# Layer-norm sums on ScalarE, and every load ahead of the transposes, in a gated cross-attention and block-quantized MLP kernel

## The chip, the cores and the metric

The kernel runs on one NeuronCore of one Trainium2 chip. The metric is the device time of one execution in microseconds (us). The core's engines run at the same time, each through its own list of instructions, in order: TensorE (PE, matrix products; PEld loads its weights), VectorE (DVE), ScalarE (ACT), GpSimd (POOL) and SyncE (SP, which only issues transfers here). They wait for each other by semaphores. Transfers (DMA) are issued from the lists of SP, ScalarE and GpSimd.

## What is computed

For x of 4 batches x 1024 tokens x 256, and a context of 4 x 154 x 256:

```python
x = x + tanh(g_xattn) * attention(layernorm(x), ctx)     # 16 heads of 16, Wq Wk Wv Wo with biases
x = x + tanh(g_ffn) * ffn(layernorm(x))
# attention's mask: query i sees context j only if i >= j - 154 + 1024
# ffn: block_quant(x) @ block_quant(w_fc).T + b_fc; gelu; block_quant(h) @ block_quant(w_proj).T + b_proj
# block_quant: blocks of 32 share the exponent of their largest value; 3 bits of mantissa
```

For all but the last 154 tokens of a batch the mask blocks every context position, the softmax is then uniform, and the attention is the same row for all of them: the mean of the values, projected.

## The kernel before

The 4 MB of x are 32 tiles of 128 tokens (8 for each batch), worked in 9 slots of 2 or 4 tiles (`SLOTS`). For a tile without attention, x1 is x plus one row `res_mean` of its batch, which GpSimd adds in place in `xin` by an accumulating transfer (`add_means`). The last two tiles of each batch need the real attention: `norm_rows`, `turn_rows`, `project_q`, `project_k`, `project_v`, five blocks of `scores`, `exp_scores`, `scale_probs`, transposes of the probabilities, `weigh_values`, `project_attention`, and at the end `att_residual` on VectorE, which adds the result to `xin`.

The layer norm of the second half, for each slot s: VectorE takes `bn_stats` of each tile (`stats_x`, L841) and `bn_aggr` (`aggregate_x`, L846); GpSimd adds eps (L342) and takes the power -1/2 (`rstd_x`, L344); VectorE makes `shift` (`shift_x`, L852); ScalarE writes the normalised tiles (`norm_x`, L669). VectorE then quantizes them (`x_max`, `x_power`, `x_inverse`, `x_round`, `x_scale`), SP transposes them by a transfer (`turn_x`), and TensorE multiplies (`fc`, L524 for the bias and L526). ScalarE takes the gelu (L679), VectorE quantizes h (`h_max` L898, `h_power`, `h_inverse`, `h_round` L916, `h_scale` L925), SP transposes it (`turn_h`), TensorE projects (`proj`, L540 and L543), and VectorE adds (`add_y`, L936) into `result`, which SP stores.

At the start the weights of the MLP are quantized by VectorE (`w_max`, `w_steps`, `w_round`, `w_scale`) and transposed by SP (`turn_w`, L249). The biases of the MLP are split into three bf16 parts by GpSimd and placed by six small transfers (`place_biases`).

The order of each engine is written out by hand as a list of calls at the end of its block; nothing reorders it. A call that waits holds everything behind it on its engine. SP's list mixes loads, transposes and stores in one queue. Buffers set further waits: five of h (`gelu(n)` waits for `h_round(n-5)`), four of hq, three of hqT.

## Time and profile before

| | |
|---|---|
| median of 3 runs | 223.76 us (223.33 to 226.68) |
| the profiled execution | 225.06 us, of which the span from first to last instruction is 223.3 |
| VectorE busy | 196.4 us, 88% of the span |
| TensorE busy | 177.8 us, 80% |
| ScalarE busy | 128.8 us, 58% |
| GpSimd busy | 35.9 us, 16% |
| granted TensorE clock, mean | 0.881 |
| read from HBM | 8.11 MB |

A busy time is the union of an engine's instructions, so overlapping ends are counted once. The bracket behind a row of a timeline says how long the engine had been idle ahead of it, and what ended that. Line numbers are those of the kernel before.

### The profile page before, as it was taken

To read this page: it belongs to the slowest core of one execution; us is meant where nothing else is said; L and a number is where in the kernel's file an instruction comes from. 1 tells how busy PE (TensorE), PEld (TensorE's weight loads), DVE (VectorE), ACT (ScalarE), POOL (GpSimd) and SP (SyncE) were. 2 spreads that over 40 slices of the span, in tenths; PEclk is the share of its full clock that TensorE was granted. 3 is DMA by queue.
4 is the path that set the end of the run, shared out by engine and by line. 5 is a ranking of instruction groups with operands and counts; after the bars stand their busy time and mean duration, and the time that the engine had idled before them with its cause. 6 is when DMAs were issued, how large, how long until landed. Compare 5 with 4: busy or idle time off the path is not lost.

```text
span 223.3 us, 3826 instructions
## 1 busy us (share of the span) xinstructions
PE 177.8 (80%) x1269; PEld 112.0 (50%) x1269; DVE 196.4 (88%) x447; ACT 128.8 (58%) x367; POOL 35.9 (16%) x65
## 2 busy tenths in 40 slices
PE   7544659987298999769999983999997899909743
PEld 2222457544164755546675562565666455505522
DVE  7459696899988999999998999995599999899981
ACT  2201355779999645669836969763398953511200
POOL 7073114243037000202004100000200000300000
PEclk9885556999679999958999999699999999976978
DMA  4994946986861955752330454270042455226673
GB/s 107 253 359 106 226 146 119 188 167 141 143 156 48 155 118 141 115 124 48 109 81 1 93 143 95 48 189 3 0 98 47 94 144 141 47 47 164 144 165 118
DMA packets 62223, 26.99 MB, mean 121 GB/s; under 512 B 48243, under 2 KB 61915, under 8 KB 62203
## 3 DMA queue, kind: packets, MB, share of 16 engines
q1 hardware_dynamic: 58026, 23.45, 43.5%
q0 software_dynamic: 3072, 3.02, 8.8%
q10 hardware_dynamic: 1104, 0.27, 0.5%
q8 instruction: 10, 0.16, 0.3%
q14 instruction: 11, 0.08, 0.1%
HBM read 8.11 MB, written 4.19 MB: 55 GB/s over the span
## 4 chain that ended last, share of the span: by engine, by line
DVE 34%; PE 28%; issue 12%; ACT 9%; DMA 7%; POOL 7%; SPq 2%; DVEq 0%; POOLq 0%; ACTq 0%
DVE h_amax L898 6%; PE fc_ps L526 5%; DVE hqi L916 5%; ACT probs L645 4%; DVE hq L925 4%; DMA proj_rest<-in_L_ffn_b_proj 4%; PE fc_ps L524 3%; PE upper L507 3%; DMA xin<-in_x 2%; DVE neg_max L804 2%; DVE probs L822 2%; DVE xqi L884 2%; POOL rstd L344 2%; PE y_ps L543 2%; PE lower L443 2%
## 5 line engine op out<-in xcount | busy, mean ns | idle before, releaser
L679 ACT ACTIVATE h<-fc_ps 128x512 f32<-128x512 f32 x64 | 38.2, 633 | 27.5 <-PE fc_ps L526 27.2
L543 PE MATMUL y_ps<-wprojT,hqT 128*128 128x256 bf16 x256 | 38.1, 299 | 7.7 <-DMA hqT<-hq 7.7
L916 DVE TENSOR_TENSOR hqi<-h,h_inv 128x1024 int16<-128x1024 f32 x32 | 39.1, 1222 | 0.0
L526 PE MATMUL fc_ps<-wfcT,xqT 128*128 128x512 bf16 x128 | 39.1, 386 | 0.0
L898 DVE TENSOR_REDUCE h_amax<-h 128x32 f32<-128x1024 f32 x32 | 39.0, 1218 | 0.0
L543 PEld LDWEIGHTS y_ps<-wprojT,hqT 128*128 128x128 bf16 x256 | 26.7, 106 | 15.5 <-DMA hqT<-hq 9.8
L524 PE MATMUL fc_ps<-bias,ones_b 96*128 96x512 bf16 x64 | 25.2, 393 | 3.2 <-ACT h L679 3.1
L925 DVE TENSOR_TENSOR hq<-hqi,h_pow 128x1024 bf16<-128x1024 int16 x32 | 22.1, 689 | 0.0
L342 POOL TENSOR_TENSOR ve<-mv,eps 128x4 f32<-128x4 f32 (+1 forms) x9 | 5.5, 611 | 101.6 <-DVE mv L846 101.6
L669 ACT ACTIVATE xn<-xin,shift,rstd 128x256 f32<-128x256 f32 x32 | 16.9, 609 | 5.3 <-DVE shift L852 5.3
L526 PEld LDWEIGHTS fc_ps<-wfcT,xqT 128*128 128x128 bf16 x128 | 12.8, 100 | 12.5 <-issue 1.1
L645 ACT ACTIVATE probs<-upper,neg_max 128x128 f32<-128x128 f32 (+2 forms) x48 | 14.7, 326 | 3.0 <-DVE neg_max L804 3.0
L540 PE MATMUL y_ps<-bias,ones_b 96*128 96x256 bf16 x32 | 9.7, 303 | 7.4 <-DVE result L936 7.3
L484 PE MATMUL lower<-ident_f,probs 128*128 128x128 f32 (+3 forms) x64 | 10.8, 310 | 5.8 <-DVE probs L822 5.8
L936 DVE SCALAR_TENSOR_TENSOR result<-y_ps,gate_y,xin 128x512 f32<-128x512 f32 x16 | 12.0, 753 | 3.1 <-PE y_ps L543 3.0
L352 POOL DMA_DIRECT2D xin<-res_mean x7 | 9.0, 1287 | 25.6 <-DMA xin<-in_x 23.7
L841 DVE BATCH_NORM_STATS2 bn<-xin 128x6 f32<-128x256 f32 x32 | 12.9, 420 | 0.0
L524 PEld LDWEIGHTS fc_ps<-bias,ones_b 96*128 96x128 bf16 x64 | 6.3, 99 | 10.5 <-ACT h L679 3.2
L484 PEld LDWEIGHTS lower<-ident_f,probs 128*128 128x128 f32 (+3 forms) x64 | 7.3, 124 | 8.5 <-DVE probs L822 6.4
L645 ACT ACTIVATE probs<-lower,neg_max 128x154 f32<-128x154 f32 (+1 forms) x32 | 11.2, 374 | 0.2 <-DVE neg_max L804 0.2
L656 ACT ACTIVATE probsT<-lower 128x416 f32<-128x416 f32 (+3 forms) x16 | 8.8, 548 | 3.6 <-PE lower L484 3.6
L635 ACT ACTIVATE qdiag<-lower,query_mask 128x320 f32<-128x320 f32 x16 | 7.1, 529 | 6.3 <-PE lower L444 6.3
(137 smaller groups left out, 340.2 us busy)
## 6 DMA issues: line engine op xcount, KB each, us to landing
xin<-in_x SPq DMA_DIRECT2D x8, 256.0 KB, 4.0
xin<-in_x SPq DMA_DIRECT2D x4, 512.0 KB, 4.8
xin<-res_mean POOLq DMA_DIRECT2D x4, 512.0 KB, 6.4
out<-result SPq DMA_DIRECT2D x8, 256.0 KB, 2.4
out<-result SPq DMA_DIRECT2D x4, 512.0 KB, 3.2
wfc_raw<-in_L_ffn_w_fc SPq DMA_DIRECT2D x2, 512.0 KB, 9.4
wproj_raw<-in_L_ffn_w_proj SPq DMA_DIRECT2D x2, 512.0 KB, 11.7
xin<-res_mean POOLq DMA_DIRECT2D x3, 256.0 KB, 4.5
```

The source lines that it names most:

```text
L484: last = tr(turned_ps[u][0:n, hg * P:(hg + 1) * P], probs[:, at:at + n], ident_f[:, :])
L524: mm(fc_ps[i][:, :], ones_b[:, :], bias3[:, i * HALF:(i + 1) * HALF], start=True, stop=False)
L526: last = mm(fc_ps[i][:, :], xqT[:, s % 2, KC * t + c, :], wfcT[:, 4 * i:4 * i + 4, c, :], start=False, stop=(c == KC - 1))
L543: last = mm(y, hqT[:, n % TBUF, c, :], wprojT[:, c, :], start=False, stop=(c == HC - 1))
L645: last = run(probs[:, at:at + keys], in_ps[:, m // 2, m % 2 * keys:(m % 2 + 1) * keys], ACT.Exp, bias=neg_max[:, b, rb, m:m + 1], accum_ou ...
L669: last = run(xn[:, s % 2, t, :].rearrange("p (n w k) -> p n k w", w=BLK, k=PAIR), xin[:, FIRST_TILE[s] + t, :].rearrange("p (n k w) -> p n ...
L679: run(h[:, n % HBUF, i * HALF:(i + 1) * HALF].rearrange("p (n w k) -> p n k w", w=BLK, k=PAIR), fc_ps[i][:, :].rearrange("p (n k w) -> p n ...
L841: nc.vector.bn_stats(bn[:, s % 2, n - FIRST_TILE[s], :], xin[:, n, :]).then_inc(bn_done[s % 2], 1)
L898: red(h_amax[:, n % HBUF, :].rearrange("p (n k) -> p n k", k=PAIR), h[:, n % HBUF, :].rearrange("p (n w k) -> p n k w", w=BLK, k=PAIR), AX ...
L916: tt(pairs(hqi[:, n % 2, :]), pairs(h[:, n % HBUF, :]), over_block(h_inv[:, n % HBUF, :]), ALU.mult)\
L925: tt(pairs(hq[:, n % QBUF, :]), pairs(hqi[:, n % 2, :]), over_block(h_pow[:, n % HBUF, :]), ALU.mult)\
L936: stt(out=result[:, s % 2, t:t + 2, :], in0=y_ps[p % 2][:, :, :], scalar=gate_y[:, 0:1], in1=xin[:, 2 * p:2 * p + 2, :], op0=ALU.mult, op1 ...
```

## The change

The first part concerns loads. On SP's queue all loads now stand ahead of the first transposing transfer; before, nine loads of x and that of Wq stood among the transposes. `bo` is loaded by SP as the third transfer, and the rows of the MLP's biases, `bq` and `place_biases` move to ScalarE's queue.

The second part concerns the layer norm. From slot 2 on its sums are taken by ScalarE: `sum_x` copies a tile and accumulates its sum, GpSimd makes the negative mean (`mean_x`), `square_x` squares the tile less its mean and accumulates, and GpSimd makes `ve`, `rstd` and `shift` (`rstd_late`). VectorE's `stats_x`, `aggregate_x` and `shift_x` remain for slots 0 and 1 only.

The third part concerns two biases. `bq` is added by ScalarE in `spread_q` (`bq_mask`), now in 8 pieces instead of 4, and `bo` by an accumulating transfer into `xin` (`add_bo`), instead of by products of a row of ones on TensorE. The lists of all engines are written anew.

```diff
+            def mean_x(s):
+                k = SIZE[s]
+                pool.wait_ge(sum_done[s % 2], of_parity(SIZE, s) - SIZE[s % 2])
...
+                nc.gpsimd.tensor_scalar(x_mean[:, s % 2, 0:k], x_sum[:, s % 2, 0:k], -1.0 / D, None, ALU.mult)\
+                    .then_inc(mean_x_done, 1)
+
+            def rstd_late(s):
...
+                nc.gpsimd.tensor_scalar(ve[:, s % 2, 0:k], x_square[:, s % 2, 0:k], 1.0 / D, EPS, ALU.mult, ALU.add)\
+                    .then_inc(ve_done, 1)
...
+                nc.gpsimd.tensor_tensor(rstd[:, s % 2, 0:k], ve[:, s % 2, 0:k], minus_half[:, 0:k], ALU.pow)\
+                    .then_inc(rstd_done, 1)
...
+                nc.gpsimd.tensor_tensor(shift[:, s % 2, 0:k], x_mean[:, s % 2, 0:k], rstd[:, s % 2, 0:k], ALU.mult)\
+                    .then_inc(shift_x_done, 1)
+            def add_bo(b):
+                pool.wait_ge(gbo_done, 1)
+                pool.wait_ge(rowsn_done, b + 1)
+                pool.dma_start(xin[:, ROWS_TILE[b]:ROWS_TILE[b] + 2, :], gated_bo[:, None, :].broadcast_to([P, 2, D]),
+                               accum_op=ALU.add).then_inc(bo_added[b], 16)
...
-                    last = mm(q_ps[:, c, :], bq_row[:, c * P:(c + 1) * P], ones_f[:, :], start=False, stop=True)
...
-                    mm(wo_ps[:, t, :], ones_f[:, 0:P], bo_rows[0:1, :], start=True, stop=False)
...
-                for j in range(4):
-                    last = run(qdiag[:, :, :, j, :], q_ps[:, :, :].rearrange("p c (n r) -> p c n r", r=32), ACT.Copy,
-                               scale=query_mask[:, j:j + 1])
+                for c in range(KC):
+                    for j in range(4):
+                        last = run(qdiag[:, c, :, j, :], q_ps[:, c, :].rearrange("p (n r) -> p n r", r=32), ACT.Identity,
+                                   bias=bq_mask[:, c, j:j + 1], scale=query_mask[:, j:j + 1])
...
+            def sum_x(n):
...
+                if needs_attention(n):
+                    act.wait_ge(resa_done, b + 1)
+                else:
+                    act.wait_ge(x1_in[g], 16)
...
+                run(xn[:, s % 2, t, :], xin[:, n, :], ACT.Copy, accum_out=x_sum[:, s % 2, t:t + 1]).then_inc(sum_done[s % 2], 1)
+
+            def square_x(n):
...
+                act.wait_ge(mean_x_done, s - 1)
...
+                run(xn[:, s % 2, t, :], xin[:, n, :], ACT.Square, bias=x_mean[:, s % 2, t:t + 1],
+                    accum_out=x_square[:, s % 2, t:t + 1]).then_inc(square_done[s % 2], 1)
...
             def att_residual(b):
-                dve.wait_ge(rowsn_done, b + 1)
+                dve.wait_ge(bo_added[b], 16)
```

SP's list, from the context of the other batches to the first transposes, before (`L216` loads x, `L231` a half of w_proj, `L240` and `L241` place the biases, `L249` transposes a weight, `L255` x):

```order
L224 DMA ctx<-in_ctx 26x3x256
L234 DMA wk_sb<-in_L_xattn_Wk 128x2x256
L240 DMA bias<-fc_parts 1x16x64
L241 DMA bias<-proj_parts 1x4x64
...
L216 DMA xin<-in_x 128x2x256
L249 DMA_TRANSPOSE wfcT<-hq 128x8x128 x2
L234 DMA wq_sb<-in_L_xattn_Wq 128x2x256
L216 DMA xin<-in_x 128x4x256
L255 DMA_TRANSPOSE xqT<-xq 128x4x128
```

and now:

```order
L243 DMA wk_sb<-in_L_xattn_Wk 128x2x256
L243 DMA wq_sb<-in_L_xattn_Wq 128x2x256
L240 DMA wproj_raw<-in_L_ffn_w_proj 128x1024
L222 DMA xin<-in_x 128x4x256
L222 DMA xin<-in_x 128x2x256 x3
L222 DMA xin<-in_x 128x4x256
L222 DMA xin<-in_x 128x2x256
L222 DMA xin<-in_x 128x4x256
L222 DMA xin<-in_x 128x2x256 x2
L251 DMA_TRANSPOSE wfcT<-hq 128x8x128 x2
L257 DMA_TRANSPOSE xqT<-xq 128x4x128
```

Nine more loads of x and that of Wq have moved ahead of the first weight's transpose, and the transposed x of slot 0 stands behind all of them.

ScalarE's list from the first gelu (`h<-fc_ps`) to the first exponentials (`probs,den`), before:

```order
L679 ACTIVATE h<-fc_ps 128x8x2x32 x2
L611 ACTIVATE v<-lower 128x8x2x16
L612 ACTIVATE v<-lower 26x8x2x16
L620 ACTIVATE rowsn<-xin,a_shift,a_rstd 128x256 x2
L679 ACTIVATE h<-fc_ps 128x8x2x32 x6
L669 ACTIVATE xn<-xin,shift,rstd 128x4x2x32 x4
L645 ACT_TABLE_LOAD
```

and now, from the second pair of `h<-fc_ps` (`L720` is `sum_x`, `L728` `square_x`, `L639` and `L646` copies of k and v):

```order
L749 ACTIVATE h<-fc_ps 128x8x2x32 x2
L655 ACTIVATE rowsn<-xin,a_shift,a_rstd 128x256 x2
L720 ACTIVATE xn,x_sum<-xin 128x256
L639 ACTIVATE kT<-lower,bk_sb 128x154 x2
L720 ACTIVATE xn,x_sum<-xin 128x256 x3
L646 ACTIVATE v<-lower 128x8x2x16
L647 ACTIVATE v<-lower 26x8x2x16
L720 ACTIVATE xn,x_sum<-xin 128x256 x2
L728 ACTIVATE xn,x_square<-xin,x_mean 128x256 x2
L749 ACTIVATE h<-fc_ps 128x8x2x32 x2
L728 ACTIVATE xn,x_square<-xin,x_mean 128x256
L720 ACTIVATE xn,x_sum<-xin 128x256
```

Sums and squares now stand between the gelus; the first square of slot 2 comes one sum after that slot's last.

VectorE's list around the first attention residual (`xin<-upper`), before (`bn<-xin` is `stats_x`):

```order
L898 TENSOR_REDUCE h_amax<-h 128x32
L916 TENSOR_TENSOR hqi<-h,h_inv 128x1024
L829 SCALAR_TENSOR_TENSOR xin<-upper,tanh_g,xin 128x512
L841 BN_STATS bn<-xin 128x6
```

and now:

```order
L978 TENSOR_REDUCE h_amax<-h 128x32
L996 TENSOR_TENSOR hqi<-h,h_inv 128x1024
L944 TENSOR_SCALAR h_pow<-h_amax 128x32
L996 TENSOR_TENSOR hqi<-h,h_inv 128x1024
L909 SCALAR_TENSOR_TENSOR xin<-upper,tanh_g,xin 128x512
L947 TENSOR_SCALAR h_inv<-h_pow 128x32
```

No statistics stand there any more, and the residual comes after `h_max(9)` where it came after `h_max(6)`.

## Rows read from the trace of the kernel before

**Rows 1.** Busy time by stretch; columns PE, PEld, DVE, ACT, POOL, clock, DMA share, GB/s

```profile
43.06:81.52 38.46, 31.34 (x245) 19.55 (x244) 36.61 (x97) 31.88 (x89) 12.12 (x14) 0.91 0.77 142
81.52:223.30 141.78, 118.08 (x931) 74.93 (x928) 129.01 (x276) 81.16 (x234) 8.71 (x11) 0.92 0.40 95
```

**Rows 2.** Waits of VectorE from 81.52 us on: total us, times, longest

```profile
DVE xin L829 <- PE upper L507: 3.5, 2, 3.3
DVE shift L852 <- POOL rstd L344: 3.1, 3, 1.4
```

**Rows 3.** VectorE in order of time: start, duration, line, operation, operands

```profile
147.74 0.70 DVE L925 TENSOR_TENSOR hq<-hqi,h_pow 128x1024 bf16<-128x1024 int16 x1
148.33 0.18 DVE L867 TENSOR_SCALAR h_inv<-h_pow 128x32 int16<-128x32 int16 x1
...
148.50 1.23 DVE L898 TENSOR_REDUCE h_amax<-h 128x32 f32<-128x1024 f32 x1
149.62 1.23 DVE L916 TENSOR_TENSOR hqi<-h,h_inv 128x1024 int16<-128x1024 f32 x1
```

**Rows 4.** VectorE in order of time, statistics of slot 5

```profile
118.12 0.42 DVE L841 BATCH_NORM_STATS2 bn<-xin 128x6 f32<-128x256 f32 x1
118.46 0.17 DVE L864 TENSOR_SCALAR h_pow<-h_amax 128x32 int16<-128x32 int16 x1
...
118.99 0.38 DVE L846 BATCH_NORM_AGGREGATE mv<-bn 128x2 f32<-128x6 f32 x4
```

**Rows 5.** In order of time: SP's transposes, the first fc, the first gelu's table

```profile
20.90 4.85 SPq L249 DMA_TRANSPOSE wfcT<-hq  x2
...
35.82 2.58 SPq L249 DMA_TRANSPOSE wprojT<-hq  x2
...
39.47 0.38 PE L524 MATMUL fc_ps<-bias,ones_b 96*128 96x512 bf16 x1
...
40.47 1.28 ACT L679 ACT_TABLE_LOAD   x1
```

**Rows 6.** Busy time by stretch of the start, and the bytes of the whole

```profile
0.00:17.50 17.50, 9.84 (x29) 4.40 (x29) 10.50 (x24) 2.68 (x8) 8.36 (x32) 0.88 0.78 240
7.50:17.50 10.00, 4.32 (x15) 2.47 (x15) 5.29 (x10) 1.39 (x7) 4.14 (x12) 0.79 0.99 321
22.50:27.50 5.00, 3.37 (x13) 2.59 (x13) 2.78 (x12) 2.20 (x10) 0.50 (x2) 0.50 1.19 228
...
HBM read 8.11 MB, written 4.19 MB: 55 GB/s over the span
```

**Rows 7.** ScalarE in order of time

```profile
8.38 0.28 ACT L587 ACTIVATE ctxT<-lower 128x154 f32<-128x154 f32 x1
...
64.85 2.11 ACT L669 ACTIVATE xn<-xin,shift,rstd 128x256 f32<-128x256 f32 x4
66.84 0.58 ACT L656 ACTIVATE probsT<-upper 128x512 f32<-128x512 f32 x1
67.31 1.13 ACT L679 ACTIVATE h<-fc_ps 128x512 f32<-128x512 f32 x2
68.31 0.60 ACT L656 ACTIVATE probsT<-lower 64x512 f32<-64x512 f32 x1
...
75.56 1.78 ACT L635 ACTIVATE qdiag<-lower,query_mask 128x320 f32<-128x320 f32 x4 [1.71 <-PE lower L444]
```

**Rows 8.** Groups by line: the bias products of TensorE; count, busy us, mean ns

```profile
L505 PE MATMUL upper<-bo_rows,ones_f 1*128 1x256 f32 x16 | 5.4, 420 | 0.0
L444 PE MATMUL lower<-ones_f,bq_row 1*128 1x160 f32 x16 | 4.6, 372 | 0.0
```

**Rows 9.** Groups by line on GpSimd, and its smaller accumulating transfers (KB, us to landing)

```profile
L344 POOL TENSOR_TENSOR rstd<-ve,minus_half 128x4 f32<-128x4 f32 x7 | 7.8, 1108 | 0.6
L342 POOL TENSOR_TENSOR ve<-mv,eps 128x4 f32<-128x4 f32 x7 | 4.2, 605 | 69.2 <-DVE mv L846 69.2
...
xin<-res_mean POOLq DMA_DIRECT2D x3, 256.0 KB, 4.5
```

More of the change, by code:

```diff
@@ L77, in build @@
     IDLE = 1
+    BLANKS = 5
+    IDLE = 0
     Y_AFTER, Y_SPLIT = 9, 0
@@ L698, in _ @@
-            copy_probsT(3, 2); copy_probsT(3, 3); gelu(23); copy_probsT(3, 4); gelu(24); copy_probsT(3, 5); gelu(25)
-            copy_attT(3); gelu(26); gelu(27); gelu(28); norm_x(8); gelu(29); gelu(30); gelu(31)
+            load_gates(); load_wv(); load_columns(); load_rows(); tanh_gates(); copy_ctxT(0); spread_mean(0)
+            scale_bq(); place_biases(); copy_ctxT(1); copy_ctxT(2); norm_x(0); copy_ctxT(3); spread_mean(1)
+            spread_mean(2); spread_mean(3); norm_rows(0); copy_rowsT(0); norm_x(1); gelu(0); spread_q(0); gelu(1)
@@ new lines, in _ @@
+            sum_x(14); gelu(7); copy_rowsT(1); copy_probsT(0, 5); gelu(8); norm_rows(2); copy_kT(1); sum_x(15)
+            spread_q(1); gelu(9); copy_attT(0); sum_x(16); sum_x(17); copy_v(1); square_x(14); square_x(15)
+            square_x(16); square_x(17); sum_x(18); gelu(10); norm_x(4); gelu(11); exp_scores(1, 0); sum_x(19)
+            exp_scores(1, 1); exp_scores(1, 2); copy_probsT(1, 0); exp_scores(1, 3); copy_probsT(1, 1)
+            exp_scores(1, 4); gelu(12); copy_probsT(1, 2); copy_probsT(1, 3); copy_probsT(1, 4); gelu(13)
@@ new lines, in _ @@
+            copy_probsT(1, 5); norm_rows(3); copy_rowsT(2); sum_x(22); sum_x(23); copy_attT(1); sum_x(24); sum_x(25)
+            spread_q(2); sum_x(20); sum_x(21); square_x(18); copy_v(2); square_x(19); copy_kT(2); square_x(20)
+            gelu(14); square_x(21); square_x(22); gelu(15); square_x(23); norm_x(5); gelu(16); exp_scores(2, 0)
+            square_x(24); exp_scores(2, 1); square_x(25); exp_scores(2, 2); sum_x(26); exp_scores(2, 3); sum_x(27)
+            exp_scores(2, 4); copy_probsT(2, 0); gelu(17); copy_probsT(2, 1); norm_x(6); gelu(18); copy_probsT(2, 2)
@@ new lines, in _ @@
+            copy_probsT(2, 3); gelu(19); copy_probsT(2, 4); copy_probsT(2, 5); gelu(20); copy_rowsT(3); copy_attT(2)
+            spread_q(3); copy_kT(3); sum_x(28); sum_x(29); copy_v(3); square_x(26); gelu(21); square_x(27)
+            square_x(28); square_x(29); gelu(22); norm_x(7); exp_scores(3, 0); exp_scores(3, 1); exp_scores(3, 2)
+            copy_probsT(3, 0); exp_scores(3, 3); copy_probsT(3, 1); exp_scores(3, 4); gelu(23); copy_probsT(3, 2)
+            copy_probsT(3, 3); copy_probsT(3, 4); gelu(24); copy_probsT(3, 5); gelu(25); copy_attT(3); gelu(26)
```

282 lines of the change are left out of this document (151 added, 131 removed).

## Prediction

> **What bounds the kernel now.** I read three views in this order. The busy time by stretch comes first: I cut the span at the first `h_max` (43.06) and at the first attention residual (81.52), and the reader is to see that VectorE is filled to 36.61 of 38.46 us in the middle stretch and to 129.01 of 141.78 us in the last one, while ScalarE is filled to 31.88 and 81.16 and TensorE to 31.34 and 118.08 [rows 1]. So from 43 us on VectorE is the bound; ScalarE has room in the last stretch, but only 6.6 us of it in the middle one. Before 43 us no engine is full; that stretch is a chain of loads, small products and transposes. Second, the waits of VectorE in the last stretch: the two that matter are 3.5 us for the attention projection and 3.1 us, in three pieces, for `rstd` from GpSimd [rows 2]. Third, single instructions in order of time, for what one instruction costs its engine. I count a step from its start to the start of the next one, since neighbours overlap: `h_max` 1.12, `h_scale` 0.59, a small power or inverse 0.08 [rows 3]; `bn_stats` 0.34, and four `bn_aggr` 0.38 with their tail [rows 4], of which I count 0.29. `h_round` has the shape and duration of `h_max` and gets 1.13.
>
> **The change, part by part.**
>
> *Start, to the first gelu.* Before, the transposes of the weights are issued at 20.90 us and `fc(0)` starts at 39.47 [rows 5]: it stands in TensorE's order behind `project_k(0)`, `project_mean(1)`, `project_q(0)` and `project_mean(2)`, and its first gelu starts when the table load of 40.47 to 41.75 is done. After, `fc(0)` follows `turn_rows(0)`, so it waits for the last of its inputs, the transposed `x` of slot 0, which now stands on SP's queue behind every load and two weight transposes. The loads read 8.11 MB [rows 6]. In the first 17.5 us 240 GB/s moved, that is 4.2 MB. The other 3.9 MB take 12.2 us at the 321 GB/s of 7.5 to 17.5 us, so they end at 29.7; at the 228 GB/s of 22.5 to 27.5 us, where transposes run among them, they take 17.1 us and end at 34.6 [rows 6]. Behind them come three transposes: about 1.3 us each where nothing is queued (2.58 for two), 2.4 us each where loads are (4.85 for two) [rows 5]: 3.9 to 7.2 us. So `fc(0)` starts between 33.6 and 41.8. I take 35, since nothing else is left on the queue by then. Its gelu starts some 1.0 us later (half of `fc(0)` and the hand-over; the table load runs meanwhile) and its two halves end at about 37; before they end at 42.9, 1.13 after the table load. VectorE gets `x_max(0)` no later than before, because `load_x(6)` no longer waits behind `place_biases` and `bo` comes third on SP's queue. `place_biases` now stands on ScalarE ahead of `copy_ctxT(1)`, six issues; before, ScalarE began that copy only when the context rows were in, so I cost it at nothing; if the split biases are late, everything behind it on ScalarE (the rest of the context, `norm_rows(0)`) is late by the same time. A gain of 5.9 us at this point, bounds -1 and 7.
>
> *To the first attention residual.* Here ScalarE gets most of the new work. Between the end of `gelu(0)` and `copy_attT(0)` its list now holds: 9 gelus at 1.02 (9.2), `spread_q` twice (6.6), `norm_rows` twice (2.0), 10 sums (3.7), 8 squares (3.7), `copy_kT` twice (1.2), `copy_v` (0.6), the five `exp` groups (6.3), `norm_x` twice (4.0), six `copy_probsT` (2.7), `copy_rowsT` (0.3): 40.3 us, and two table loads of 1.28 [rows 5], 42.9. Before, the same stretch held 23.1 and the two loads. The prices: four `norm_x` rows take 1.99 from start to start, a gelu of two halves 1.00, `copy_probsT` 0.47, four `spread_q` of before 1.78 with their tail, of which I count 1.65 [rows 7]; the rest are smaller groups of like shapes, the same before and after. A copy of 256 columns with its accumulator has no row: it lies between 0.28 (154 columns, accumulator, no operand column) and 0.50 (256 columns, bias and scale from columns), and the square, with one column, between the same two. I take 0.37 and 0.46, in proportion to columns and operands. The eight `spread_q` (160 columns, bias and scale) lie between 0.28 and 0.50 each, so 2.2 to 4.0; I take 3.3 against the 1.65 before. The removed bias products (16 of 0.37, 16 of 0.42 [rows 8]) shorten TensorE, which doesn't end this stretch.
>
> The Trainium skill (ScalarE: Activation LUTs, section What ACT_TABLE_LOAD costs) gives 186 ns plus 0.833 ns a column, 93 ns for each operand column, and an overlap of 93 ns: 0.31 for the sum and 0.40 for the square, estimates by that page; its figures leave out the accumulator's read, and by them the forecast would be 1.1 us lower.
>
> GpSimd now stands between sum and square (one operation) and between square and normalisation (three), 0.6 us each and 1.1 for the power [rows 9]: about 0.9 and 2.6 us with the hand-overs. What ScalarE has in its list between them covers most: for slots 2 and 3 about 1.2 us stay open, for slots 4 to 8 about 6.5 (1.4 before and 5.1 after the squares). Then come `copy_attT` 0.6, `project_attention` without bias 2.1, and the residual: 37 + 42.9 + 1.2 + 2.7 = 83.8, against 81.5 before. So the gain of the start is used up here, and ScalarE, not VectorE, sets this stretch: VectorE's list up to there holds 42.4 us from about 38 on, and would be done at 80.4.
>
> *From there to the end.* VectorE now comes to the residual with `h_max(9)` done, where it had `h_max(6)` before. Its list behind the residual differs by 14 `bn_stats` (4.8), the aggregations and shifts of slots 5 to 8 (1.3), `att_stats(3)` with what follows (0.8), 3 `h_max` and 3 `h_round` (6.8), 2 `h_scale` and some small ones (1.7), 2 `add_y` (1.3): 16.7 us less, 112.3 instead of 129.0. The 3.1 us of waiting for `rstd` [rows 2] go too, since `shift_x` is gone from slot 2 on. ScalarE's list there grows by 16 sums, 18 squares and two `spread_q` (17.5) less two gelus: about 97 us plus the 6.5 of open hand-overs, and TensorE's falls to about 107; both stay under VectorE's. I count 4 of the 6.5 us as late for VectorE, as its h tiles hide the others. 141.8 - 16.7 - 3.1 + 4 = 126.0.
>
> The four `add_bo` are transfers like the `add_means` of two tiles, which land 4.5 us after their issue [rows 9]; they have the time from `norm_rows` to the residual, tens of us, and are costed at nothing. Without that cover each would hold the residual for that landing, 18 us in all.
>
> *Sum:* 83.8 + 126.0 = 209.8 against a span of 223.3: 13.5 us less. The profiled execution took 225.06 in all, the median of the runs is 223.76, 0.6% below it; I take the gain off the median: 223.76 - 13.5 = 210.3, say 210.5.
>
> **Rivals.**
>
> *The transposes come late (chance 0.14).* Speaking for it: a transpose issued among loads took twice as long as one alone [rows 5]. At the late bound, 41.8, the 7 us reach the residual in full, ScalarE's list being full there: 217.5. Against it: by then no load is left to compete.
>
> The Trainium skill (DMA: Bandwidth & Descriptors, section Queues, rings and completion order) says that each DMA engine consumes descriptors in ring order; by that rule the transposes can't pass the loads, and the trace agrees as far as the 4.85 us for two goes; no run here shows it alone.
>
> *The hand-overs aren't covered (0.15).* ScalarE, GpSimd, ScalarE, GpSimd, ScalarE in turn for each slot, and VectorE's `x_max` behind it. Fully open for slots 4 to 8 it is 5 x 3.5 = 17.5 instead of the 4 counted: 224; half open 217 to 218. I put it at 221. For it: the square and `norm_x` follow their sums in ScalarE's order with few instructions between. Against: VectorE has several h tiles to do meanwhile.
>
> *Slower: ScalarE stands at a sum whose residual isn't done (0.09).* `sum_x(18)`, `sum_x(20)`, `sum_x(28)` and `sum_x(30)` wait for the attention residuals, and behind them in ScalarE's order stand the gelus, `copy_v` and `exp` of the next batch, on which TensorE and VectorE wait. One wait of VectorE for that projection was 3.3 us long [rows 2]. If ScalarE is held 5 us at each of the four, 20 us are added: 230. From 4.5 us each on the kernel is slower by over 2%. Against it: the lists place these sums behind other copies of ScalarE's.
>
> **How the numbers follow.** The forecast has 0.62, with 204 to 216 as its own range: bounds of the start, of sums and squares, and of the hand-overs. Faster or slower by 2% is what a measurement of this kernel can tell from no change: below 219.3, above 228.2. Faster: the forecast 0.62 and most of the late transposes, 0.12, 0.74. Within 2%: 0.02 of those and the hand-overs, 0.17. Slower: 0.09. The range 204 to 221 leaves out the slower case, half of the hand-overs' case and a little below.
>
> **What would show it.** In the changed kernel's trace: `fc(0)` at about 35 and the first residual at about 84 with `h_max(9)` done; ScalarE about 9 tenths busy between; sums at 0.37 and squares at 0.46 a step; no VectorE wait for `rstd` from slot 2 on; VectorE's busy time near 184 and ScalarE's near 157. Wrong if `fc(0)` starts after 40, if ScalarE idles before squares or `norm_x` for over 8 us in all, or if VectorE's idle time after the first residual is over 20 us.

## The result, and the profile after

The changed kernel takes 0.9872 of the time of the kernel before, 95% interval 0.9835 to 0.9909: 1.3% faster, where 6% had been forecast. The medians of all executions are 223.78 and 224.88 us; some executions were disturbed, and the ratio leaves those out. The profiled execution's span is 219.3 us against 223.3.

Busy time by stretch of the changed kernel, cut as in [rows 1] at the first `h_max` and the first attention residual (columns as there):

```profile
0.00:39.53 39.53, 23.39 (x67) 12.99 (x68) 30.30 (x80) 13.63 (x40) 16.27 (x41) 1.00 1.01 261
39.53:88.78 49.25, 41.77 (x304) 26.61 (x304) 43.80 (x88) 46.82 (x153) 13.26 (x18) 0.93 0.75 114
88.78:219.30 130.52, 105.96 (x868) 68.19 (x866) 113.48 (x222) 94.38 (x296) 12.74 (x20) 0.91 0.46 93
```

The first `h_max` comes 3.5 us earlier, the stretch up to the residual is 10.8 us longer than before, and the last one 11.3 us shorter. The reader is to see that VectorE, which filled 36.61 of 38.46 and 129.01 of 141.78 us before, now leaves 5.5 and 17.0 us empty, while ScalarE fills 46.82 of 49.25 us in the middle. The DMA share up to 39.5 us is 1.01, at 261 GB/s, and 0.75 in the middle.

The waits of VectorE behind the first residual (columns and stretch as in [rows 2]):

```profile
DVE h_amax L978 <- ACT h L749: 7.7, 4, 4.8
DVE result L1016 <- PE y_ps L566: 5.8, 2, 5.0
```

The waits for `rstd` and for the attention projection of [rows 2] are gone. In their place VectorE waits for gelus and for the MLP's second product. The rows of the start and the steps of ScalarE, for each engine in order of time:

```profile
24.85 7.07 SPq L251 DMA_TRANSPOSE wfcT<-hq  x2
31.96 1.54 SPq L257 DMA_TRANSPOSE xqT<-xq  x1
...
36.00 0.59 PE L547 MATMUL fc_ps<-bias,ones_b 96*128 96x512 bf16 x1 [5.49 <-DMA xqT<-xq]
36.38 1.06 PE L549 MATMUL fc_ps<-wfcT,xqT 128*128 128x512 bf16 x2
...
35.14 1.28 ACT L749 ACT_TABLE_LOAD   x1
38.76 0.63 ACT L749 ACTIVATE h<-fc_ps 128x512 f32<-128x512 f32 x1 [0.66 <-PE fc_ps L549]
40.95 3.12 ACT L678 ACTIVATE qdiag<-lower,bq_mask,query_mask 128x160 f32<-128x160 f32 x8 [1.56 <-PE lower L467]
...
48.57 0.40 ACT L720 ACTIVATE xn<-xin 128x256 f32<-128x256 f32 x1
48.97 0.40 ACT L720 ACTIVATE xn<-xin 128x256 f32<-128x256 f32 x1
...
50.37 0.49 ACT L728 ACTIVATE xn<-xin,x_mean 128x256 f32<-128x256 f32 x1
50.87 1.10 ACT L749 ACTIVATE h<-fc_ps 128x512 f32<-128x512 f32 x2
...
84.73 0.64 ACT L704 ACTIVATE attT<-upper,bv_sb 128x154 f32<-128x154 f32 x2
```

`fc(0)` starts at 36.00. The transposed `x` that it waits for is issued at 31.96, behind two weight transposes that took 3.5 us each to issue; TensorE is idle for 5.49 us until it lands. A sum takes 0.40 us from start to start (48.57 to 48.97), a square 0.50 (50.37 to 50.87), eight `spread_q` 2.98 (the next gelu starts at 43.93). Last, a piece of the chain that ends last (start us, us, what):

```profile
50.13 0.61 DVE hq L1005
...
50.76 9.06 DMA hqT<-hq
...
59.86 1.06 PE y_ps L566 x8
...
61.02 0.09 DVE result L1016
...
62.44 1.13 DVE x_amax L938
```

The transpose of h tile 1 lands 9.06 us after it could start. TensorE's `proj(1)` waits for it, VectorE's `add_y(0)` waits for that, and the probabilities of batch 0 stand behind `add_y(0)` in VectorE's list. The waits themselves are short here: TensorE is idle for 2.17 us ahead of `proj(1)`, and VectorE for 0.74 us ahead of `add_y(0)`.

### The profile page after: what moved, and what is told of

The parts are those of the page before. It is cut to its first block, busy times and chain, and to the rows that moved or that the text cites. A ratio compares the mean times of both kernels' runs of the same rounds, so it can differ in the third digit from the quotient of the medians.

```text
span 219.3 us, 3857 instructions
## 1 busy us (share of the span) xinstructions
PE 171.1 (78%) x1237; PEld 107.8 (49%) x1237; DVE 187.6 (86%) x388; ACT 154.8 (71%) x489; POOL 42.3 (19%) x78
## 4 chain that ended last, share of the span: by engine, by line
DVE 22%; issue 21%; DMA 14%; PE 14%; SPq 14%; ACT 10%; POOL 3%; POOLq 0%; DVEq 0%; ACTq 0%
DMA hqT<-hq 13%; SPq L222 7%; PE y_ps L566 5%; DVE h_amax L978 4%; DVE hq L1005 4%; ACT h L749 3%; SPq L251 3%; DVE hqi L996 3%; PE fc_ps L549 3%; ACT qdiag L678 3%; DVE neg_max L884 3%; DMA xqT<-xq 2%; PE fc_ps L547 2%; DVE probs L902 2%; DVE xqi L964 1%
## 5 line engine op out<-in xcount | busy, mean ns | idle before, releaser
L749 ACT ACTIVATE h<-fc_ps 128x512 f32<-128x512 f32 x64 | 37.4, 629 | 11.0 <-PE fc_ps L549 10.4
L549 PE MATMUL fc_ps<-wfcT,xqT 128*128 128x512 bf16 x128 | 40.4, 398 | 0.0
L566 PEld LDWEIGHTS y_ps<-wprojT,hqT 128*128 128x128 bf16 x256 | 26.0, 105 | 23.2 <-DMA hqT<-hq 18.3
L547 PE MATMUL fc_ps<-bias,ones_b 96*128 96x512 bf16 x64 | 25.9, 404 | 6.9 <-DMA xqT<-xq 6.1
L339 POOL TENSOR_SCALAR x_mean<-x_sum 128x4 f32<-128x4 f32 (+1 forms) x7 | 4.4, 632 | 55.1 <-ACT xn L720 55.1
L728 ACT ACTIVATE xn<-xin,x_mean 128x256 f32<-128x256 f32 x26 | 13.2, 509 | 2.3 <-POOL x_mean L339 2.3
L678 ACT ACTIVATE qdiag<-lower,bq_mask,query_mask 128x160 f32<-128x160 f32 x32 | 12.4, 488 | 2.1 <-PE lower L467 2.1
L720 ACT ACTIVATE xn<-xin 128x256 f32<-128x256 f32 x26 | 10.8, 426 | 3.5 <-DVE xin L909 3.5
L368 POOL DMA_DIRECT2D xin<-gated_bo x4 | 5.0, 1243 | 35.4 <-ACT rowsn L655 35.4
L688 ACT ACTIVATION_READ_ACCUMULATOR probs<-upper,neg_max 128x1 f32 x48 | 11.5, 242 | 0.0
```

The lines of the kernel that those rows point to most:

```text
L547: mm(fc_ps[i][:, :], ones_b[:, :], bias3[:, i * HALF:(i + 1) * HALF], start=True, stop=False)
L549: last = mm(fc_ps[i][:, :], xqT[:, s % 2, KC * t + c, :], wfcT[:, 4 * i:4 * i + 4, c, :], start=False, stop=(c == KC - 1))
L566: last = mm(y, hqT[:, n % TBUF, c, :], wprojT[:, c, :], start=False, stop=(c == HC - 1))
L678: last = run(qdiag[:, c, :, j, :], q_ps[:, c, :].rearrange("p (n r) -> p n r", r=32), ACT.Identity, bias=bq_mask[:, c, j:j + 1], scale=que ...
L688: last = run(probs[:, at:at + keys], in_ps[:, m // 2, m % 2 * keys:(m % 2 + 1) * keys], ACT.Exp, bias=neg_max[:, b, rb, m:m + 1], accum_ou ...
L749: run(h[:, n % HBUF, i * HALF:(i + 1) * HALF].rearrange("p (n w k) -> p n k w", w=BLK, k=PAIR), fc_ps[i][:, :].rearrange("p (n k w) -> p n ...
```

## The experiments

Ratios are to the kernel before, as 0.9872 is. The theories: S, ScalarE's list alone sets the middle stretch, and VectorE's list the last one (the prediction's view); D, the transfers hold the transposes back. Later a third: after the change the work of each batch, handed from engine to engine, is as long as VectorE's list.

The changed kernel itself was not run again beside the experiments; each ratio goes by the kernel before, run on the same chip. The time of the first residual comes from one profile of each kernel. Two runs below, `e13_fc14_early` and `e17_half_max_last`, are the changed kernel up to that residual, and theirs come at 88.4 and 91.4 us, against 88.8. So differences of 3 us in that time show nothing by themselves.

### One part at a time

`e4_loads_only`: the kernel before, with part one alone.

```diff
-load_square(wk_sb, Wk, wk_in); place_biases(); load_x(6); turn_w(0)
-turn_w(1); load_square(wq_sb, Wq, wq_in); load_x(2); turn_x(0); load_x(7); turn_w(2); ...
+load_square(wk_sb, Wk, wk_in); load_x(6); load_square(wq_sb, Wq, wq_in); load_x(2); load_x(7); load_x(3)
+load_x(4); load_x(5); load_x(10); load_x(8); load_x(9); load_x(11); place_biases(); turn_w(0); turn_w(1); turn_x(0)
```

> The kernel before with the first part alone: all loads issued ahead of the first transposing transfer (its own order of loads otherwise), the placing of the split biases behind them on SP; everything else as before. By the forecast's step for the start fc(0) comes 4.5 us earlier than 39.5 and the whole gains 3 to 6 us, since VectorE's list follows it. By theory D the transposes wait behind the loads: fc(0) at 36 to 40, the first h transposes compete with the accumulations, and the whole moves by less than 2 us either way.

Measured 0.9992 [0.9948, 1.0036]. In order of time, `fc(0)` and the first residual:

```profile
37.38 0.63 PE L524 MATMUL fc_ps<-bias,ones_b 96*128 96x512 bf16 x1
...
79.88 0.74 DVE L829 SCALAR_TENSOR_TENSOR xin<-upper,tanh_g,xin 128x512 f32<-128x512 f32 x1
```

`fc(0)` comes 2.1 us earlier than in [rows 5], the residual 1.6 us. The first part alone is worth half a per cent at most.

`e3_stats_dve`: part two undone.

```diff
-norm_rows(1); sum_x(6); copy_kT(0); sum_x(7); ...
+norm_rows(1); copy_kT(0); copy_v(0); gelu(2); gelu(3); ...
-rstd_late(2); mean_x(3); rstd_late(3); ...
+rstd_x(2); rstd_x(3); ...
+... h_inverse(0); stats_x(6); ...; aggregate_x(2); ...; shift_x(2); ...
```

> The changed kernel with only the second part undone: the statistics of slots 2 to 8 are again bn_stats and bn_aggr on VectorE, at the places of the kernel before relative to the h tiles, and GpSimd's rstd as before; the loads stay ahead, the q bias stays on ScalarE, add_bo stays. VectorE gets back 26 bn_stats of 0.34, 26 bn_aggr and 7 shifts, about 11 us; ScalarE loses about 23 us. If VectorE's list sets the stretch after the first residual (the forecast's view), the whole is 6 to 10 us slower than the changed kernel, about 230. If the sums cost as much on ScalarE as they save on VectorE, it is within 2 us of it.

Measured 1.0226 [1.0140, 1.0312], 3.6% over the changed kernel. Its first residual comes at 95.8 us and its last stretch lasts 132.8, only 2.3 more than in the changed kernel, although VectorE is busy there for 119.1 us instead of 113.5. That was the first sign that VectorE's list no longer sets the last stretch. Why its middle stretch is 7 us longer was not tried.

`e6_old_bias`: part three undone (`spread_q` in four pieces again); `e10_q_bias_product`: of it the q bias alone; `e11_no_add_bo`: the transfers of the output bias left out.

```diff
+mm(q_ps[:, c, :], bq_row[:, c * P:(c + 1) * P], ones_f[:, :], start=False, stop=True)      # e6, e10
+mm(wo_ps[:, t, :], ones_f[:, 0:P], bo_rows[0:1, :], start=True, stop=False)                # e6
-dve.wait_ge(bo_added[b], 16)                                                              # e6, e11, with add_bo
```

> The changed kernel with its third part undone: the biases of q and of the output projection are again products on TensorE (32 of 0.4 us), spread_q again four pieces, and the four add_bo transfers go. ScalarE loses 1.4 us a batch, the DMA engines 1 MB of accumulation. I had costed add_bo at nothing and spread_q at 1.65 us a batch. By theory S the first residual comes 2.8 us earlier (two spread_q ahead of it) and the whole 3 to 5 us; by theory D about 2 us through the two add_bo ahead of 60 us; if TensorE's extra 13 us count, slower by 1 to 3 us.

> The changed kernel with only the bias of q back as products on TensorE (16 of 0.4 us) and spread_q in four pieces; the output bias stays with add_bo. Undoing both biases had cost 4.5%: project_q(0) stands ahead of fc(1) while TensorE runs at half its rate, and four attention residuals waited 1.2 to 2.5 us for the products. If the q bias holds the start of the list (fc(1) and h_max(1) 1.7 us late in that run), this one is 1 to 3 us slower than the changed kernel; if ScalarE's 1.4 us a batch count as the forecast had it, it is 2 to 4 us faster.

> The changed kernel without add_bo: the gated output bias of the attention rows is left out altogether, so nothing replaces the four accumulating transfers of 256 KB. I had costed them at nothing. If they are free: within 1 us of the changed kernel. If they take part in the contention (two are issued at 29.9 and 46.6 us, ahead of the transposes of x and h): first residual 1 to 3 us earlier, the whole 1 to 3 us less.

Measured 1.0325 [1.0245, 1.0404], 0.9900 [0.9849, 0.9951] and 0.9848 [0.9778, 0.9918]. Only the first differs from the changed kernel. The waits of VectorE in `e6_old_bias` show where most of its 10 us lie:

```profile
DVE h_amax L984 <- ACT h L755: 10.3, 8, 4.1
DVE xin L915 <- PE upper L536: 7.5, 4, 2.5
```

All four residuals wait for the projection, 7.5 us in all; in the kernel before two did, 3.5 us [rows 2], and in the changed kernel none does. The four products of the output bias for each batch stand between `copy_attT` and the residual. `add_bo` by itself costs nothing that the interval can tell. It does lengthen transposes: without it the longest landing of an h transpose falls from the 9.06 us above to 4.7 (`e11_no_add_bo`), though the `add_means` of 0.75 MB are still issued beside it, and the time stays:

```profile
DMA to landing us min/median/max: 3.0/3.1/4.7
```

Each part was undone under an order that was written for all three. The prices do not add up, and taking one part away also takes away the fit of the order.

### The start

`e8_late_all`: GpSimd's transfers late (as in `e5_pool_late` below), two x loads behind the transposed x of slot 0, and two more later still, as in `e1_late_x`.

```diff
-load_x(3); load_x(4); load_x(5); load_x(10); load_x(8); load_x(9); load_x(11); turn_w(1); turn_w(0); turn_x(0)
+load_x(3); load_x(10); load_x(11); turn_w(1); turn_w(0); turn_x(0); load_x(4); load_x(5)
```

> GpSimd's transfers late as above, the loads of slots 6 and 7 only after the fourth h transpose, and the loads of segments 4 and 5 behind the transposed x of slot 0, so that the first weight transposes stand behind 1.5 MB less. Theory D: fc(0) at 32 to 34 us instead of 36.0, first residual at 81 to 84, whole 213 to 217. If ScalarE's list takes over as the bound: the stretch from the first h_max to the first residual stays at 49 and the whole ends at 217 to 219.

Measured 1.0210 [1.0169, 1.0251]; the late transfers of GpSimd cost more than the start could bring. The start itself, in order of time:

```profile
31.01 0.59 PE L548 MATMUL fc_ps<-bias,ones_b 96*128 96x512 bf16 x1 [0.20 <-DMA xqT<-xq]
...
35.41 1.28 ACT L750 ACT_TABLE_LOAD   x1
36.70 1.13 ACT L750 ACTIVATE h<-fc_ps 128x512 f32<-128x512 f32 x2
...
37.98 1.22 DVE L979 TENSOR_REDUCE h_amax<-h 128x32 f32<-128x1024 f32 x1
```

With `fc(0)` 5.0 us earlier, the first `h_max` comes 1.6 us earlier: `norm_x(1)` and the table load stand ahead of the first gelu on ScalarE, and end at 36.7.

`e1_late_x`: the loads of slots 6 and 7 and their two accumulating transfers late, nothing else.

```diff
-load_x(10); load_x(8); load_x(9); load_x(11); turn_w(1)
+load_x(10); load_x(11); turn_w(1)
-store(0); turn_h(3); turn_x(2)
+store(0); turn_h(3); load_x(8); load_x(9); turn_x(2)
-add_means(8); add_means(9); rstd_late(2); mean_x(3); rstd_late(3)
+rstd_late(2); mean_x(3); rstd_late(3); add_means(8); add_means(9)
```

> The changed kernel, with two of the twelve x loads (slots 6 and 7, 0.77 MB, not read before about 105 us) issued only after the fourth h transpose, and the two accumulating transfers on the same rows put behind the rstd of slot 3 on GpSimd. Theory D (transfers bound the first 60 us: the DMA share is 0.98 to 1.23 from 10 to 60 us in the changed kernel): the loads end 2 us earlier, fc(0) starts at about 34 instead of 36.0, the first h transposes land in 3 to 5 us instead of 9.1, and the stretch from the first h_max to the first residual shrinks from 49.4 to about 47: 3 to 5 us off the whole. Theory S (ScalarE's list alone sets that stretch): fc(0) comes 2 us earlier, the stretch stays at 49 to 50, 2 us off the whole at most.

Measured 0.9851 [0.9762, 0.9939], not to be told from the changed kernel. `fc(0)` started at 33.3, the first `h_max` at 37.4, and the residual at 89.8, no earlier than 88.8, where either theory had it 2 us earlier or more.

### Transfers against ScalarE's list

Four places for GpSimd's accumulating transfers, each with ScalarE's sums and squares whole and cut to 32 of 256 columns:

```diff
-run(xn[:, s % 2, t, :], xin[:, n, :], ACT.Copy, accum_out=...)                  # e2, e7, e12, e16; squares alike
+run(xn[:, s % 2, t, 0:32], xin[:, n, 0:32], ACT.Copy, accum_out=...)
-add_means(5); add_means(4); add_bo(1); mean_x(2); att_rstd(3); add_means(8); add_means(9); ...      # e5, e7
+add_means(4); mean_x(2); att_rstd(3); rstd_late(2); mean_x(3); pool.wait_ge(h_rounded, 4); add_means(5); add_bo(0); ...
-pool.dma_start(xin[:, n:n + k, :], res_mean[...], accum_op=ALU.add)             # e9, e12; left out: e14, e16
+nc.gpsimd.tensor_tensor(rows, rows, res_mean[...], ALU.add)
```

> The changed kernel, with ScalarE's 26 sums and 26 squares over 32 of the 256 columns (so the statistics of those slots leave the other columns out); order, waits and GpSimd's part stay. A step should fall by 0.19 us (224 columns at 0.833 ns, from the 0.40 and 0.49 measured), 18 steps of it before the first residual. Theory S: copy_attT(0) and the first residual come 3.4 us earlier, at about 85.4 us, and the whole loses 3 to 6 us. Theory D: the residual moves by less than 1 us and the whole by less than 1.5 us.

> The changed kernel with five accumulating transfers of GpSimd moved out of the stretch from 29 to 60 us, where the DMA engines are full: the residual means of slots 4, 6 and 7 and the gated output bias of batches 0 and 1 (1.8 MB) are issued only after h_round(3). Loads and ScalarE as in the changed kernel. Theory D (the h and x transposes wait behind the accumulating transfers; in the short-sums run the second h transpose held TensorE 6.95 us and VectorE 6.6 us): the transposes of slot 1 and of h tiles 0 to 2 land in about 3 us instead of up to 9.1, the first residual comes 3 to 5 us earlier than 88.8, and the whole is 3 to 5 us under the changed kernel, 216 to 218. Theory S (ScalarE's list sets the stretch): first residual and whole within 1 us of the changed kernel, since ScalarE's list is as long as before.

> The run before with ScalarE's sums and squares over 32 of 256 columns as well (the statistics leave the other columns out). With the columns alone the whole had not become shorter. If the transfers had hidden ScalarE's list, the shorter sums are worth something now: 2 to 4 us under the run with GpSimd's transfers late. If neither bounds, the two are equal within 1 us.

> The changed kernel with seven of its eleven accumulating transfers (the residual means of slots 4, 6 and 7 and all four add_bo, 2.25 MB) done as additions on GpSimd at the same places of its list; loads, ScalarE and TensorE untouched. Moving them had only moved the wait (the first residual at 98 us); this takes them off the DMA engines. Theory D: with no transfer beside them the h transposes of tiles 0 to 3 land in about 3 us each instead of up to 9.1; the waits of TensorE for hqT fall from 14.5 to under 8 us, the first residual comes 3 to 6 us before 88.8, and the whole is 214 to 217. Rival: GpSimd's additions of 1024 columns take over 2 us each and slow VectorE beside them: equal or slower. Theory S: first residual and whole within 1 us.

> The run before with ScalarE's sums and squares over 32 of 256 columns (the statistics leave the other columns out). With the accumulating transfers in place the short sums had made the kernel 1.3% slower, the second h transpose landing after 12.9 us. If ScalarE's list is what sets the stretch once the transfers are away, this is 2 to 4 us faster than the run with GpSimd's additions; if the collision was all, equal within 1 us.

> The changed kernel with eight of its eleven accumulating transfers left out (the residual means of segments 4, 5, 8 and 9 and all add_bo, 2.5 MB; those terms are missing from the sums that follow), nothing in their place. GpSimd's additions had taken the collisions away (longest landing of an h transpose 4.4 us instead of 9.1) but VectorE's busy time in the middle stretch rose from 43.9 to 47.8 us. If VectorE's slowing had eaten the gain: first residual at 85 to 86, the whole 2 to 4 us less than the changed kernel. If ScalarE's list is the bound as soon as the transfers are away: the first residual stays at 88 to 89 and the whole within 1 us of the run with GpSimd's additions.

> The run before with ScalarE's sums and squares over 32 of 256 columns as well. If both the transfers and ScalarE's list hold the middle stretch, this one shows what is under them: first residual at 83 to 85 (the 83.8 that I had forecast) and the whole at 213 to 216, 2 us under the run with GpSimd's additions and short sums. If VectorE's own list is the next bound, 86 to 88 as in that run.

Measured, with the time of the first residual in the profile:

| accumulating transfers | sums over 256 columns | over 32 columns |
|---|---|---|
| as in the change | 0.9872 [0.9835, 0.9909], 88.8 us | `e2` 1.0000 [0.9956, 1.0044], 92.9 us |
| moved behind `h_round(3)` | `e5` 1.0315 [1.0252, 1.0378], 98.1 us | `e7` 1.0113 [1.0036, 1.0190], 94.6 us |
| seven as additions on GpSimd | `e9` 0.9892 [0.9843, 0.9942], 88.9 us | `e12` 0.9782 [0.9686, 0.9878], 87.7 us |
| eight left out | `e14` 0.9855 [0.9789, 0.9921], 85.9 us | `e16` 0.9683 [0.9627, 0.9739], 84.9 us |

The short sums stand in both stretches: 18 of the 52 sums and squares come ahead of `copy_attT(0)`, the others behind it. Within each of the lower three rows, run on one chip, they lower the ratio by 2.0, 1.1 and 1.7%.

`e2`: ScalarE was busy 3.5 us less in the middle (43.3 instead of 46.8), and the ratio rose to 1.0000 instead of falling. Theory S alone is refuted. Its profile, in order of time (GpSimd's transfer, the second h tile's product, `add_y(0)`), and the landing of the h transposes:

```profile
51.55 2.58 POOL L376 DMA_DIRECT2D xin<-res_mean  x2
...
64.59 1.89 PE L566 MATMUL y_ps<-wprojT,hqT 128*128 128x256 bf16 x8 [6.95 <-DMA hqT<-hq]
...
66.59 0.75 DVE L1016 SCALAR_TENSOR_TENSOR result<-y_ps,gate_y,xin 128x512 f32<-128x512 f32 x1 [6.62 <-PE y_ps L566]
```

```profile
DMA to landing us min/median/max: 3.0/3.1/12.9
```

An h transpose lands in 3.1 us as a rule; the one beside the accumulating transfers of 51.55 took 12.9, and VectorE waited 6.62 us for it. In the changed kernel the longest is 9.1. But this can't be put down to the short sums: in `e17_half_max_last`, the same kernel as the changed one up to the residual, the longest took as long:

```profile
DMA to landing us min/median/max: 3.0/3.3/12.7
```

Why `e2` is slower and not equal stays open. `e5` moved five of these transfers elsewhere, and the wait moved with them:

```profile
58.97 1.36 POOL L376 DMA_DIRECT2D xin<-res_mean  x1 [5.20 <-DVE hqi L997]
59.84 1.73 POOL L368 DMA_DIRECT2D xin<-gated_bo  x1
...
70.26 1.89 PE L567 MATMUL y_ps<-wprojT,hqT 128*128 128x256 bf16 x8 [5.62 <-DMA hqT<-hq]
...
72.19 0.75 DVE L1017 SCALAR_TENSOR_TENSOR result<-y_ps,gate_y,xin 128x512 f32<-128x512 f32 x1 [6.96 <-PE y_ps L567]
```

`e9` takes them off the DMA engines; the longest landing falls to

```profile
DMA to landing us min/median/max: 3.0/3.1/4.4
```

and the time stays. Theory D alone is refuted too. Two things could eat the gain. One is ScalarE's list: with short sums as well (`e12`) the ratio is 1.1% lower, though here the two intervals overlap. The other is VectorE, whose busy time in the middle rises to 47.8 us. By shape, its `h_round` and `h_max` in that stretch, of the changed kernel:

```profile
L978 DVE TENSOR_REDUCE h_amax<-h 128x32 f32<-128x1024 f32 x10 | 12.2, 1215 | 4.3 <-ACT h L749 4.3
L996 DVE TENSOR_TENSOR hqi<-h,h_inv 128x1024 int16<-128x1024 f32 x9 | 11.0, 1219 | 0.0
```

and of `e9` (count, busy us, mean ns), last, by its start, the one `h_round` that ran beside an addition:

```profile
L1012 DVE TENSOR_TENSOR hqi<-h,h_inv 128x1024 int16<-128x1024 f32 x9 | 12.7, 1409 | 0.0
L994 DVE TENSOR_REDUCE h_amax<-h 128x32 f32<-128x1024 f32 x10 | 12.1, 1215 | 1.7 <-ACT h L765 1.7
...
L880 DVE SCALAR_TENSOR_TENSOR a_shift<-a_mv,a_rstd 128x2 f32<-128x2 f32 x3 | 2.6, 874 | 0.0
...
45.07 2.93 DVE L1012 TENSOR_TENSOR hqi<-h,h_inv 128x1024 int16<-128x1024 f32 x1
```

Operations with two inputs that run beside GpSimd's additions take longer (the means of `h_round` go from 1219 to 1409 ns, of the small `a_shift` from 155 to 874); the reduction with one input does not. The Trainium skill (SBUF — State Buffer, section Who interferes with whom) says that a VectorE instruction with two inputs in SBUF contends with a GpSimd instruction that reads SBUF, and a reduction never does; these rows agree.

`e14` and `e16` leave the transfers out and show what lies under them. Transfers alone: 0.9855, nothing that can be told from 0.9872. Sums alone: slower. Both: 0.9683, 1.9% under the changed kernel and, on the same chip, 1.7% under `e14`, with the first residual at 84.9, near the 83.8 that the prediction had for it. So neither the transfers nor ScalarE's list is the only bound: each keeps the other's shortening from showing. The stretches of `e16`:

```profile
38.67:84.87 46.20, 40.05 (x306) 25.79 (x306) 43.40 (x87) 42.80 (x153) 6.66 (x12) 0.95 0.45 80
84.87:213.50 128.63, 105.01 (x867) 67.67 (x865) 113.01 (x222) 89.88 (x296) 12.51 (x19) 0.91 0.44 92
```

VectorE fills 43.4 of 46.2 us of the middle there, so its list is close below. Where the joint gain lies is less sure. Against the changed kernel 3.9 us of it lie ahead of the residual and 1.9 behind, but against `e14` only 1.0 ahead and 2.3 behind, all from single profiles.

### The last stretch

`e13_fc14_early`: one step moved, to take away a wait of VectorE of 4.85 us for gelu(14); `e15_fc14_late_x`: that and `e1_late_x` together.

```diff
-proj(11); project_v(2); project_k(2); fc(14)
+proj(11); fc(14); project_v(2); project_k(2)
-spread_q(2); sum_x(20); ... square_x(20); gelu(14); square_x(21)
+spread_q(2); gelu(14); sum_x(20); ... square_x(20); square_x(21)
```

> The changed kernel with one step moved: fc(14) stands ahead of project_v(2) and project_k(2) in TensorE's order instead of behind them, and gelu(14) right behind spread_q(2) in ScalarE's. In the changed kernel VectorE has nothing left behind the second residual and its h_round(13) and waits 4.85 us for gelu(14); in the kernel before statistics stood there. If that idle time is a loss of the whole (VectorE's list sets the last stretch): h_max(14) 3 to 4 us earlier and the whole 2 to 4 us less, 0.9 to 1.8%. If the attention of batch 2, which now starts 0.9 us later, sets the end: within 1 us.

> The changed kernel with fc(14) early and the loads of slots 6 and 7 and their two accumulating transfers late, as in the first run of this study (which alone stood at 0.985). If the two savings lie in different stretches and add up: 0.5 to 1% under the changed kernel by the one and 1 to 1.8% by the other, 215 to 218. If VectorE waits elsewhere instead: no better than the better of the two.

Measured 1.0032 [0.9977, 1.0087] and 0.9914 [0.9866, 0.9962]: the first is 1.6% slower than the changed kernel, the second no better than it. In order of time in `e13_fc14_early`:

```profile
117.64 0.39 PE L547 MATMUL fc_ps<-bias,ones_b 96*128 96x512 bf16 x1 [2.96 <-DMA xqT<-xq]
...
127.57 0.80 DVE L884 TENSOR_REDUCE neg_max<-lower 128x4 f32<-128x616 f32 x1 [5.82 <-PE lower L491]
```

`fc(14)` now waits for the transposed x of slot 4, `project_v(2)` stands behind it, and VectorE waits 5.8 us for the scores of batch 2, which had come without a wait. So the 4.85 us can't be had by this move: the attention of batch 2 was on its way meanwhile.

`e17_half_max_last` and `e18_half_max_middle`: VectorE's list shortened by itself.

```diff
-h[:, n % HBUF, :].rearrange("p (n w k) -> p n k w", w=BLK, k=PAIR), AX.X, ALU.max
+h[:, n % HBUF, :].rearrange(...)[:, :, :, 0:BLK // 2 if n >= 14 else BLK], AX.X, ALU.max      # e18: n < 10
```

> The changed kernel with h_max of tiles 14 to 31 over half of the columns (the block maxima leave the other half out): a reduction of 512 instead of 1024 columns, 1.13 us a step down to about 0.60, 18 of them: 9.5 us less in VectorE's list behind the second residual. If VectorE's list sets the last stretch (the forecast's third step): 7 to 9.5 us off the whole, a ratio to the changed kernel of 0.96. If the attention of each batch, from the turned rows over q, k, scores and probabilities to its residual, sets it: VectorE's waits grow by as much and the whole loses under 3 us.

> The same for tiles 0 to 9, which stand ahead of the first residual: 10 steps, 5.3 us less in VectorE's list of 43.9 in a stretch of 49.4. By the two runs without accumulating transfers, that stretch hangs on the transfers and on ScalarE's list: the first residual moves by less than 2 us and the whole by less than 2. If VectorE's list is as much a bound there as the other two: 3 to 5 us.

Measured 0.9860 [0.9756, 0.9964] and 0.9973 [0.9930, 1.0017]. The middle and the last stretch of `e17_half_max_last`, and its shortened operation by shape:

```profile
39.52:91.39 51.87, 40.51 (x305) 25.34 (x305) 43.70 (x88) 47.19 (x153) 13.88 (x18) 0.93 0.80 108
91.39:219.70 128.31, 104.75 (x868) 67.98 (x865) 105.43 (x222) 94.24 (x296) 10.87 (x20) 0.91 0.51 94
```

```profile
L978 DVE TENSOR_REDUCE h_amax<-h 128x32 f32<-128x512 f32 x18 | 12.3, 684 | 9.9 <-ACT h L749 9.9
```

VectorE is busy for 8.0 us less in the last stretch than in the changed kernel, and the stretch is 2.2 us shorter; its idle time grows from 17.0 to 22.9 us, that ahead of `h_max` from 7.7 to 9.9. (The middle of this profile, where nothing was changed, is 2.6 us longer.) In the middle the same cut brings nothing: the ratio is higher than the changed kernel's, as with the short sums. So VectorE's list alone is a bound of the changed kernel in neither stretch. In eleven runs that kept the order of the change behind the residual (`e1`, `e2`, `e5`, `e7`, `e8`, `e9`, `e12`, `e14`, `e16`, `e17`, `e18`) the last stretch lasted 128.3 to 131.1 us, whatever was taken from VectorE, ScalarE or the transfers. The third theory fits that, but it is left over and not shown. Two rivals were not tried: TensorE, busy for 104.75 of the 128.31 us, and the h transposes, for which TensorE waits 11.1 us in the last stretch of the changed kernel; no run of these eleven shortened the work of either. Which hand-over of the batches' work would hold the stretch at 128 was not tried beyond `e13_fc14_early`.

## Why the prediction was wrong

The profiled span is 219.3 against the sum of 209.8: 5.0 us of the 9.5 lie ahead of the first residual, 4.5 behind it.

**The start: direction right, 2.4 us too good.** `fc(0)` at 36.0 for 35, inside its bounds. The loads' issue ended at 24.8; the weight transposes behind them took 3.5 us each to issue where I had taken 1.3 to 2.4. Then the two halves of gelu(0) ended at 39.4 and not at 37, since the two products of 512 columns of each half took 1.06 us after 5.49 us of idle TensorE, where the pair took 0.59 in the kernel before. `e8_late_all` shows the floor under this step: even with `fc(0)` at 31 the first `h_max` starts at 38.0. That `place_biases` costs nothing held: TensorE's product for `mean_residual(1)` was done 3 us before VectorE came to it.

**The middle: the list right, the step wrong.** From the end of gelu(0), 39.39, to `copy_attT(0)`, 84.73, ScalarE was busy for 42.9 us and idle for 2.4; the forecast had 42.9 and 1.2. Sums 0.40 for 0.37, squares 0.50 for 0.46, `spread_q` 3.0 for 3.3. The idle time is for the most part not the hand-overs through GpSimd (0.41) but the wait of 1.56 for q. From the end of `copy_attT(0)` to the residual 3.4 us passed instead of 2.1, since two `h_round` stood ahead of it on VectorE. So in the forecast's own terms the 5.0 us are 2.4 of the start, 1.2 of idle time and 1.4 of this last step. The step that failed is "ScalarE, not VectorE, sets this stretch": taken alone, ScalarE's list does not. Its sums cut short bring nothing with the accumulating transfers where the change has them (`e2`, 1.0000) and 1.7% of the whole, by the profiles only in part ahead of the residual, once eight of those are left out (`e16` against `e14`). The transfers are a list that I never summed. I had costed the four `add_bo` at nothing, since their readers have time. Alone they do cost nothing that the interval can tell (`e11_no_add_bo`, 0.9848); what they lengthen is transposes on the same DMA engines, 9.1 us for the longest instead of 4.7 without them. The Trainium skill (DMA: Bandwidth & Descriptors, section Queues, rings and completion order) says that a DMA engine takes turns between the queues that it has work for, a packet at a time; the longest landings, 9.1 us beside the accumulating transfers and 4.4 without most of them (`e9`), agree with that, and no run shows the turns themselves.

**The last stretch: VectorE's saving was sized right, its worth was not.** The step that failed here is that VectorE's list sets the stretch, so that each us taken from the list is a us of time. Its busy time is 113.5 us for the 112.3 of the list, and the waits for `rstd` went as forecast. But the sum to 126.0 keeps 13.7 us of waits beside the list, and 17.0 came: together the 4.5 us. The two long waits:

```profile
121.79 1.22 DVE L978 TENSOR_REDUCE h_amax<-h 128x32 f32<-128x1024 f32 x1 [4.85 <-ACT h L749]
...
213.97 1.89 PE L566 MATMUL y_ps<-wprojT,hqT 128*128 128x256 bf16 x8 [1.11 <-DMA hqT<-hq]
215.90 0.75 DVE L1016 SCALAR_TENSOR_TENSOR result<-y_ps,gate_y,xin 128x512 f32<-128x512 f32 x1 [5.05 <-PE y_ps L566]
```

and the end of the kernel before:

```profile
218.84 1.05 PE L543 MATMUL y_ps<-wprojT,hqT 128*128 128x256 bf16 x8 [0.15 <-DMA hqT<-hq]
219.93 0.75 DVE L936 SCALAR_TENSOR_TENSOR result<-y_ps,gate_y,xin 128x512 f32<-128x512 f32 x1 [3.00 <-PE y_ps L543]
```

The wait of 4.85 us for gelu(14) is where statistics stood in the list before [rows 4]. At the end VectorE waits 5.05 us instead of 3.0: the last product of 8 took 1.89 us at a granted clock of 0.50 (1.2 GHz), after two waits of 1.1 us for transposes, and 1.05 at 1.00 (2.4 GHz) in the kernel before. `e17_half_max_last` tests the step: eight us less of VectorE's list bring 2.2. VectorE's busy time fell by 15.5 us through the change, and 11.3 came out. What holds the stretch at about 128 stays open.

**The bias products: not credited.** The prediction says of them only that they shorten TensorE, "which doesn't end this stretch", and credits nothing for the residuals behind the first. `e6_old_bias` brought 7.5 us of waits of the four residuals.

**The rivals.** The hand-overs are covered: ScalarE waits 2.3 us for `x_mean` and 1.3 us for `shift` in all; that rival's 221 is close by number only. No sum holds ScalarE for long (3.5 us in three waits for residuals). The late transposes came at 36.0, not 41.8. Of what I had named as proof against me nothing occurred (`fc(0)` before 40, VectorE's idle time 17.0, under 20): the limit of 20 us was set too wide to see a loss of 4.5.

**What beats the change.** No kernel that computes the whole did so by more than its interval: 0.9851 for `e1_late_x` is the lowest.
